# Decay factors by a transpose, a DRAM scratch and broadcast loads; a product on four quarters; a new order of finer stages; fp16 V in the recurrence

### What does this kernel compute?

```python
# x: (32, 256, 128), adj: (32, 256, 256); four layers, each on the layer norm of x
x = x + L0_gnn(layernorm(x), adj)      # relu(x W_upd + mean over neighbours of x W_msg + bias)
x = x + L0_ffn(layernorm(x))           # soft slices of the nodes -> 64 states -> _hydra -> back to the nodes
x = x + L1_gnn(layernorm(x), adj)      # masked attention, elu
x = x + L1_ffn(layernorm(x))           # recurrence over 256 steps
# _hydra (8 heads, 64 states, 64 wide), forward and on the flipped sequence:
dt = softplus(dt + dt_bias)
dA = exp(dt * -exp(A_log))             # the decay factor of each step and head
h = h * dA_t + dBx_t                   # ys = h C, scanned over 64 steps
yg = (y + x_og * skip) * silu(z)
yg = yg * rsqrt(mean(yg ** 2) + 1e-5) * norm_w
ot = yg @ hy_out_w.T                   # then spread to the nodes by the slice weights, and @ out_w.T
# recurrence, one step:
i, o = sigmoid(xi_t + h @ V_i), sigmoid(xo_t + h @ V_o)
g = tanh(xg_t + h @ V_c)
c = h * c + i * g
h = o * tanh(c)
```

### Which lines change?

In `graphs`, the exponents (`DT_A`, 128x16) are transposed by TensorE, the exponential makes a 16x128 tile of them, and one DMA stores that to a DRAM scratch whose lines have 65 places per head, the first of them zero. Two broadcast DMAs load a line to 64 partitions each; the scans read this tile, the backward one with a negative step. The mask products on GpSimd and the block matmuls for the decay are gone. The product with the last weights runs as 16 matmuls of 64x64x128 instead of 8 of 128x128x128 with zeros in half of the weights. Long stages are cut into several, two new groups of signals (`dt`, `gate`) are made, and every engine has a new order. In `recurrence`, the low part of h is multiplied by one fp16 copy of V (clamped to the fp16 range) instead of two bf16 parts, and the addition of the output and the aggregate of the layer norm move to other steps.

```diff
@@ ORDER (the other engines likewise) @@
     "tensor": """
-        hyd.out+ hyd.squares+ slc.pooled1+ hyd.token_rows+ slc.states+ hyd.add+ slc.statesT+ slc.sharesT+
-        hyd.project_bc slc.norm att.norm hyd.project_x slc.logits0 gnn.norm att.bilinear slc.logits1 gnn.hidden0
-        att.values0 att.values1 att.logits0 att.logits1 slc.logits2 hyd.decay_bw gnn.hidden1 slc.logits3 hyd.cb
-        hyd.transpose gnn.messages0 hyd.decay_fw hyd.project_z att.weights0 att.weights1 slc.pooled0
-        gnn.messages1 hyd.y att.out""",
+        hyd.out+ hyd.squares+ slc.pooled1+ hyd.token_rows+ slc.states+ hyd.add+ slc.statesT+ slc.sharesT0+
+        hyd.project_bc hyd.project_x0 slc.sharesT1+ hyd.project_x1 slc.sharesT2+ slc.sharesT3+ hyd.project_x2
+        slc.norm att.norm hyd.project_x3 slc.logits0 att.bilinear dt.turn gnn.norm slc.logits1 att.values0
+        att.values1 att.logits0 gate.project0 gnn.hidden0 slc.logits2 gnn.hidden1 hyd.cb att.logits1 slc.logits3
+        gate.project1 gnn.messages0 att.weights0 gate.project2 gate.project3 hyd.transpose slc.pooled0
+        att.weights1 gnn.messages1 hyd.y att.out""",
@@ graphs, sync @@
+                def store_decay(i):
+                    if isinstance(i, int) and i == 0:
+                        sp.wait_ge(decay_cleared, 16)
+                    sp.wait_ge(*s["dt_act"].at("decay", i))
+                    lines = decay_dram[bass.ds(i, 1), :, 0:2 * H * LINE].rearrange("o b (k t) -> k (o b) t", t=LINE)
+                    sp.dma_start(lines[:, :, 1:LINE], decay_row[:].rearrange("k (b t) -> k b t", b=2)).then_inc(decay_stored, 16)
+
+                def load_decay(i):
+                    sp.wait_ge(decay_stored, i * 16 + 16)
+                    if started(i - 1):
+                        sp.wait_ge(*s["hyd_dve"].at("scan_fw", i - 1))
+                    for b in range(2):
+                        sp.dma_start(dec[b * 64:(b + 1) * 64, :], decay_lines[bass.ds(2 * i + b, 1)].to_broadcast([64, DECAY_LINE])
+                                     ).then_inc(decay_loaded, 16)
@@ graphs, vector @@
                     def stage(i):
-                        dve.wait_ge(*s["hyd_pool"].at(f"starts_{way}", i))
-                        dve.wait_ge(*s["hyd_pe"].at(f"decay_{way}", i))
+                        dve.wait_ge(*s["dt_pool"].at(f"starts_{way}", i))
+                        dve.wait_ge(decay_loaded, i * 32 + 32)
+
                         line = seed[:, e].rearrange("p h t -> p (h t)")
-                        V.tensor_tensor_scan(out=line, data0=bank[5 - e][:, :], data1=line, initial=0.0, op0=ALU.mult, op1=ALU.add
+                        factors = dec[:, 2 * H * LINE:H * LINE:-1] if e else dec[:, 0:H * LINE]
+                        V.tensor_tensor_scan(out=line, data0=factors, data1=line, initial=0.0, op0=ALU.mult, op1=ALU.add
                                              ).then_inc(*hyd.give(f"scan_{way}"))
@@ graphs, scalar @@
                 def hyd_decay(i):
-                    act.wait_ge(*s["hyd_dve"].at("dt_a", i))
-                    if started(i - 1):
-                        act.wait_ge(*s["hyd_pool"].at("decay_fw", i - 1))
-                    S.activation(DECAY, DT_A, ACT.Exp).then_inc(*hyd.give("decay"))
+                    act.wait_ge(*s["dt_pe"].at("dt_turned", i))
+                    if started(i - 1):
+                        act.wait_ge(decay_stored, i * 16)
+                    S.activation(decay_row[:], bank[6][0:2 * H, 384:512], ACT.Exp).then_inc(*delta.give("decay"))
@@ graphs, tensor @@
+                def hyd_turn_dt(i):
+                    pe.wait_ge(*s["hyd_dve"].at("bc_tap0", i))
+                    pe.wait_ge(*s["dt_dve"].at("dt_a", i))
+                    T.transpose(bank[6][0:2 * H, 384:512], DT_A, ident).then_inc(*delta.give("dt_turned"))
+
-                def hyd_decay(e, way):
...
-                        T.matmul(bank[5 - e][:, :], w["block"], rep[:, e].rearrange("p h t -> p (h t)"), start=True, stop=True
-                                 ).then_inc(*hyd.give(f"decay_{way}"))
...
-                def hyd_z(i):
-                    pe.wait_ge(*s["hyd_dve"].at("scan_bw", i))
-                    project(bank[4], range(KT)).then_inc(*hyd.give("z"))
+                def hyd_z(j):
+                    def stage(i):
+                        if j == 0:
+                            if started(i - 1):
+                                pe.wait_ge(*s["hyd_dve"].at("x", i - 1))
+                            pe.wait_ge(*s["hyd_pe"].at("bc_dt", i))
+                        last = project(bank[4], (j,))
+                        if j == KT - 1:
+                            last.then_inc(*gate.give("z"))
+                    return stage
@@ graphs, tensor, hyd_token_rows @@
-                    for b in range(2):
-                        for m in range(KT):
-                            last = T.matmul(bank[5 + b][:, m * 128:(m + 1) * 128], outb[:, m, b, :], w["fin"][:, m, :], start=True, stop=True)
-                        last.then_inc(*hyd.give(f"token_rows{b}"))
+                    pe.nop(nofuse=True)
+
+                    for m in range(KT):
+                        for b in range(2):
+                            for e in range(2):
+                                side = (e + b) % 2
+                                last = T.matmul(bank[5 + b][side * 64:(side + 1) * 64, m * 128:(m + 1) * 128],
+                                                outT[e * 64:(e + 1) * 64, m, b, :], w["fin"][e * 64:(e + 1) * 64, m, :], start=True, stop=True)
+                    last.then_inc(*hyd.give("token_rows"))
@@ recurrence, vector @@
                 def stats_of(c, q, turn):
                     dve.wait_ge(loaded[q], (turn + 1) * 16)
                     V.bn_stats(stats[:, q, :], x_in[:, q, :]).then_inc(*rin.give("stats"))
+
+                def var_of(c, q):
                     dve.wait_ge(*rin.at("stats", c))
                     dve.nop(nofuse=True)
                     V.bn_aggr(moments[:, q, :], stats[:, q, :]).then_inc(*rin.give("moments"))
-
-                def var_of(c, q):
...
-                        if k == 1 and exists(c - 1):
+                        if k == 0 and exists(c - 1):
                             add_out(c - 1, (q - 1) % Q)
@@ recurrence, tensor, one step @@
-                        for part, (name, shares) in enumerate((("h_high", (0, 1, 2)), ("h_low", (0, 1)))):
...
+                        for g in range(3):
+                            for share in range(3):
+                                T.matmul(gates[q % 2][g][:, k * B:(k + 1) * B], w["v"][:, share, g * F:(g + 1) * F],
+                                         h_parts[:, 0, :], start=False, stop=True, skip_group_check=True)
+                        if exists(before[1]):
+                            pe.wait_ge(*s["rec_dve"].at(f"h_low{before[0]}", before[1]))
+                        for g, gate in enumerate("igo"):
+                            T.matmul(gates[q % 2][g][:, k * B:(k + 1) * B], w["v_near"][:, g * F:(g + 1) * F],
+                                     h_parts[:, 1, :], start=False, stop=True, skip_group_check=True).then_inc(*rec.give(f"{gate}{k}"))
```

More of the change, by code:

```diff
@@ L105 @@
     "slc_pool": ["rstd"] + [f"shares{n}" for n in range(TP)],
[L106 to L113, removed]
+    "hyd_pe": ["bc_dt", "x", "cb_skip", "xT", "y", "out", "square_sum", "token_rows", "x_added"],
+    "hyd_act": ["conv_bc", "tanh_bc", "conv_x", "tanh_x", "cb", "xT", "squares", "out", "spread0", "spread1"],
+    "hyd_dve": ["bc_tap1", "bc_tap0", "silu_bc", "x_tap1", "x_tap0", "silu_x", "scan_bw", "skip", "scan_fw", "mix_fw", "mix",
+                "gated", "mean_square", "x"],
+    "hyd_pool": ["x_bias", "skip_diag", "mix_bw", "mix_diag", "squares_half", "squares_sum", "rms"],
+    "gate_pe": ["z"],
+    "gate_act": ["z_tanh"],
+    "gate_dve": ["z_gate"],
+    "dt_pe": ["dt_turned"],
+    "dt_act": ["exp_dt", "decay"],
+    "dt_dve": ["dt_raw", "dt_neg", "dt_den", "dt_inv", "dt_s", "dt_s2"] + [f"series{k}" for k in range(SERIES)] + ["dt_log", "dt", "dt_a"],
+    "dt_pool": ["starts_bw", "starts_fw"],
     "att_pe": ["rowsT", "bilinear", "values0", "values1", "logits0", "logits1", "weightsT0", "weightsT1", "out"],
@@ L154 @@
-        gnn.messages1 hyd.y att.out""",
-    "scalar": """
[L156 to L160, removed]
@@ new lines @@
+        hyd.project_bc hyd.project_x0 slc.sharesT1+ hyd.project_x1 slc.sharesT2+ slc.sharesT3+ hyd.project_x2
[3 more added lines that the diff above has]
+        att.weights1 gnn.messages1 hyd.y att.out""",
+    "scalar": """
+        hyd.transpose+ att.exp1+ att.weights0+ att.weights1+ slc.logits3+ hyd.gated+ hyd.out+ slc.pooled0+
+        slc.pooled1+ att.elu+ hyd.spread0+ hyd.spread1+ slc.statesT+ hyd.conv_bc slc.sharesT0+ dt.exp
+        slc.sharesT1+ slc.sharesT2+ slc.sharesT3+ slc.norm att.norm hyd.activate_bc gnn.adjacency hyd.conv_x
+        dt.decay att.bilinear gnn.norm slc.logits0 att.values0 att.values1 hyd.activate_x att.logits0
```

(81 more changed lines are left out.)

192 lines of the change are left out of this document (104 added, 88 removed).

### Where does the old version spend its time?

One profiled execution on the slowest core, in us unless ns is written; L12 is line 12 of the kernel. 1 busy time (PEld: TensorE's weight loads), 2 busy tenths in 40 slices (PEclk: granted clock), 3 DMA queues, 4 the chain that ended last, 5 costly groups with the idle time before them and its releaser, 6 DMA issues. The chain is left out here.

```text
span 1327.4 us, 34832 instructions
## 1 busy us (share of the span) xinstructions
PE 1148.1 (86%) x10705; PEld 880.7 (66%) x10705; DVE 942.1 (71%) x3723; ACT 553.0 (42%) x1899; POOL 349.5 (26%) x379
## 2 busy tenths in 40 slices
PE   5589999999999999999999998478888888888886
PEld 2358778878878878877887887255555555555554
DVE  1477898898888888889889765256666666666665
ACT  0144554455455454445445444233333333333333
POOL 1134433434443443343343433000000000000000
PEclk9999999999999999999999999789999999999999
DMA  8210011001101101101100000000000000000000
GB/s 264 77 33 1 8 34 40 31 9 40 40 0 40 40 0 40 40 4 36 40 30 10 25 25 25 13 16 18 20 20 16 20 20 16 20 20 16 20 20 13
DMA packets 52503, 39.63 MB, mean 30 GB/s; under 512 B 5095, under 2 KB 49259, under 8 KB 52460
## 3 DMA queue, kind: packets, MB, share of 16 engines
q1 hardware_dynamic: 46564, 30.95, 7.7%
q10 hardware_dynamic: 5896, 8.15, 2.0%
HBM read 30.70 MB, written 8.39 MB: 29 GB/s over the span
## 5 line engine op out<-in xcount | busy, mean ns | idle before, releaser
L1698 PEld LDWEIGHTS bank<-h_parts,v_rec 128*128 128x128 bf16 x3840 | 129.9, 96 | 187.3 <-DVE h_parts L1571 178.0
L1698 PE MATMUL bank<-h_parts,v_rec 128*128 128x32 f16 x3840 | 164.4, 178 | 89.9 <-DVE h_parts L1571 89.9
L1680 PE MATMUL bank<-v_rec 128*128 128x384 bf16 x759 | 165.5, 327 | 0.0
L1643 POOL TENSOR_TENSOR rstd<-var,root 128x1 f32<-128x1 f32 x64 | 34.7, 542 | 412.5 <-DVE var L1538 412.5
L1281 PEld LDWEIGHTS bank<-statesT,w_in 128*128 128x128 f32 x1152 | 134.7, 193 | 8.2 <-issue 8.0
L1616 ACT ACTIVATE factor<-bank 128x32 f32<-128x32 f32 x256 | 51.7, 202 | 209.4 <-PE bank L1698 209.4
L1281 PE MATMUL bank<-statesT,w_in 128*128 128x128 f32 x1152 | 137.4, 276 | 0.0
L1565 DVE TENSOR_TENSOR_SCAN cell<-factor,addend 128x64 f32<-128x64 f32 x256 | 74.7, 292 | 86.0 <-ACT addend L1618 72.2
L1115 POOL TENSOR_TENSOR shares<-expo,ssum 128x512 f32<-128x512 f32 x64 | 70.1, 1096 | 155.9 <-DVE ssum L663 155.9
L1571 DVE TENSOR_TENSOR h_parts<-o_gate,tanh_c 128x32 f16<-128x32 f32 x256 | 49.2, 192 | 76.1 <-ACT tanh_c L1622 76.1
L1622 ACT ACTIVATE tanh_c<-cell 128x32 f32<-128x32 f32 x256 | 58.8, 230 | 79.6 <-DVE cell L1565 79.6
(11 more groups left out here) (227 smaller groups left out, 2575.6 us busy)
## 6 DMA issues: line engine op xcount, KB each, us to landing
adj_a<-in_adj SPq DMA_DIRECT2D x16, 512.0 KB, 3.8
adj_t<-in_adj SPq DMA_DIRECT2D x16, 512.0 KB, 4.5
x_scratch<-X SPq DMA_DIRECT2D x32, 128.0 KB, 1.9
x_in<-x_scratch SPq DMA_DIRECT2D x64, 64.0 KB, 1.8
out<-x_out SPq DMA_DIRECT2D x64, 64.0 KB
w_in<-in_in_wT ACTq DMA_DIRECT2D x1, 2336.0 KB, 14.0
w_out<-in_hy_out_wT ACTq DMA_DIRECT2D x1, 1024.0 KB, 12.2
consts<-in_consts SPq DMA_DIRECT2D x1, 352.0 KB
```

The source lines that it names most:

```text
L1680: T.matmul(bank[6][:, C:4 * C], w["v"][:, 0, 0:F], w["v"][:, n, :], start=True, stop=True)
L1698: last = T.matmul(gates[q % 2][g][:, k * B:(k + 1) * B], w["v"][:, share, g * F:(g + 1) * F], h_parts[:, part, :], start=False, stop=True, ...
```

### How fast was the old version?

| | before |
|---|---|
| median of 3 runs | 1333.43 us |
| the profiled execution: time / span | 1329.19 / 1327.4 us |
| mean granted TensorE clock | 0.986 |
| busy: TensorE, its weight loads, VectorE, ScalarE, GpSimd | 1148.1, 880.7, 942.1, 553.0, 349.5 us |
| graphs / recurrence, by the work in them | about 60 to 860 / 860 to 1327 us |
| bytes moved by DMA | 39.63 MB |
| store of x to its scratch / load from it, issue to landing | 1.9 / 1.8 us |

### What was predicted before the run?

The prediction took TensorE's work to bound the graphs and a chain of dependent steps the recurrence. From 1333.4 us it took 33 for the graphs and 20 for the recurrence, giving 1280 us, range 1260 to 1304.

### What happened to the run time?

Faster: a run takes 3.1% less time than it did.

| | before | after |
|---|---|---|
| median | 1332.78 us (4 runs) | 1291.22 us (4 runs, 1290.38 to 1293.28) |
| ratio to before, 95% interval | | 0.9691 [0.9674, 0.9708] |
| profiled execution: time / span | 1329.19 / 1327.4 us | 1290.61 / 1288.8 us |
| mean granted TensorE clock | 0.986 | 0.981 |

A forecast was written before the change was run, and what follows sets the result against it.

The forecast's parts named there:

- TensorE sets the length of a turn, not VectorE: In the graphs, TensorE, busy 96.8 of 100 us against VectorE's 85, was said to set the length of a turn.
- The saving in a full turn: In each turn of the graphs, 1.9 - 0.24 + 0.7 = 2.4 us were to be saved on TensorE.
- The decay products: In each turn of the graphs, removing the two decay products from TensorE was to save 17.1 / 9 = 1.9 us.
- the quarters: Last product of a turn, as 16 matmuls on array quarters: 1.2 us instead of 1.94, a gain of 0.7.
- The transpose: In each turn of the graphs, one added TensorE transpose was to cost about 0.24 us, the price of one 128x128 matmul.
- Two divisions by nine turns: Graphs: 400 us were taken as nine turns of about 44.4 us; decay products were priced at 17.1 / 9 = 1.9 us.
- The saving multiplied by 16 pairs: Graphs: 2.4 us a turn made 38 us over 16 pairs, 33 counted because a fuller VectorE lets some waits through.
- The rival, two DMAs in series that come too late: Graphs: decay factors' two DMAs, some 2 us each, make scans over 4 us late; near 1345 us; chance of slower 0.05.
- One product fewer behind the low part of h: Recurrence: the first gate needs one product fewer, estimated at 36 ns a step, 9 us over 256 steps.
- The aggregate's 0.18 us once a chunk: Recurrence, second step of a chunk: moving the 0.18 us aggregate later and the addition earlier returns 64 x 0.18 = 11 us.
- The two terms of the recurrence: Recurrence: 9 us from one product fewer and 11 us from the moved aggregate and addition, together 20 us.

### Why was the prediction right, and why it was 11 us too generous?

The main cause of the measured outcome is less work on TensorE in the graphs, where it is the full engine. Taking the two decay products off and running the last product on quarters shortened a full turn from 47.94 to 45.81 us, 27.9 us over 13 turns. With the work of the two decay products put back alone, the turn was 47.53 us; with the last product whole as well, 48.09 us, as long as before. The second cause is the recurrence, 14.9 us shorter: 11.2 came back when VectorE's addition and aggregate stood in the same step again, and 5.0 when the low part of h was again multiplied by two parts of V.

Point by point:

- **TensorE sets the length of a turn, not VectorE.** Right. VectorE was busy 88 of 100 us after the change, and yet two added products lengthened the turn by 1.72 us.
- **The saving in a full turn, predicted 2.4 us, of which some 2.06 would get through.** Measured 2.13. The decay products were put at 1.9 us and were worth 1.72, the quarters were put at 0.7 and were worth 0.56. The transpose was put at 0.24; it was not put to the test by itself, but with TensorE's other products as before, it and the new order together made the turn 0.15 us longer. The busy time of the last product fell by more than the turn, from 1.94 to 1.10 us; why 0.28 us of that did not reach the turn was not measured. The new order did take away 12.9 us of TensorE's waits in 400 us, but it brought 13.4 us of others.
- **Two divisions by nine turns were wrong, and luck kept the sum near.** The prediction read a turn of 44.4 us from a count of records, where nine bursts stand in a window of eight turns and a part; the turn was 47.94. And the 32 records of the decay products, two for each product and two products a turn, are eight turns' worth: 17.1 / 8 = 2.14 us of busy time a turn, not 1.9. Two such products are worth 1.72 us of a turn, so the wrong quotient was nearer than the right one.
- **The saving multiplied by 16 pairs, 38 us, of which 33 were counted because a fuller VectorE would let waits through.** This step failed. The graphs gave 23.7 (the first scan of the recurrence at 843.8 us instead of 867.5). VectorE was not the reason: in the full turns TensorE was busy 96.8 of 100 us before and 96.5 after. Only 13 turns are set by TensorE. The last two took 86.4 us against 86.0 before, and 85.7 even with the decay products' work put back; the stretch behind the last output product took 50.4 us in both kernels. In the last two turns TensorE's busy time fell from 81.2 to 76.8 us, and its wait for the exponentials of the attention, which come from VectorE by way of ScalarE, grew from 0.4 to 4.6 us: the saving turned into a wait. The granted clock was lower there as well, 0.96 on the mean against 0.98, that is, the engine had 1.2 instead of 2.4 GHz for a larger part of the time. That is at most the smaller part of it: another run with the same graphs had 0.98 in its last two turns, and they took 85.5 us.
- **Nothing was counted for the start.** The graphs' first output product came 3.6 us later, and the cast that the first load of the adjacency feeds 3.0 us later. The new zeroing of the DRAM scratch stood ahead of that load and waited for the memsets, which held the load back by 1.6 us; the weights' preparation ended 1.1 us later than before. With the zeroing moved behind the loads, the load was issued with the first memset again, the cast was 2.7 us earlier and the span 2.7 us shorter, in one execution of each; the timed medians (1289.4 and 1291.2 us) do not separate them. The start also varies by itself: in six traces of kernels that keep the zeroing in front, the first output product came between 108.9 and 116.4 us.
- **The rival, two DMAs in series that come too late.** It did not happen. The store took 1.4 us from issue to landing and the load of a line 3.9, where the prediction had 2 for each; but the factors were waited for in two turns only, 2.1 us together, and in all others they were there before the scan. The Trainium skill, DMA: Bandwidth & Descriptors, Rules for kernel authors, advises to issue a DMA early and wait on its semaphore late. This order does so, and the trace agrees, with 2.1 us of waits in 16 turns.
- **One product fewer behind the low part of h, predicted 36 ns a step, 9 us.** The mechanism was right, the term mis-sized: with two parts of V put back for the low part a step was 22 ns longer, and the recurrence 5.0 us. The prediction bounded the distance of two products by a burst of 15 (0.64 us) over their number, 43 ns, but the burst holds the wait for the low part and the latency of the last product. In the trace after, nine weight loads take 0.29 us with one of them at 96 ns, so they start 24 ns apart. The Trainium skill, TensorE: Matmul & The Clock Gate, Back-to-back issue gap, gives an issue floor of about 25 ns for products of up to 64 columns; by that rule 256 steps give 6.4 us, an estimate. The trace agrees with the floor by its 24 ns between two starts.
- **The aggregate's 0.18 us once a chunk, 11 us.** The size was right: with both instructions back in the second step, that step was 1.911 us against 1.715, and the recurrence 11.2 us longer. But it did not take the move of the aggregate. With the aggregate alone back, the recurrence took 440.5 us against 440.3. Addition, statistics and aggregate together overran the start of the scan; statistics and aggregate alone end 0.02 us ahead of it. Whether moving the aggregate alone would have done as well was not run.
- **The two terms of the recurrence, added up to 20 us.** They overlap a little: with VectorE's work in the second step, that step lasts 1.91 us with either set of products (1.911 and 1.910), so there the fp16 copy gives nothing. It then saves 3.7 us (451.5 against 455.2) and not 5.0, and 11.2 + 3.7 is the 14.9 us that the recurrence gained.

### What carries over to other kernels?

Multiply the saving of a stage by the turns in which that engine is really the full one. In this software pipeline the last turns were set by waits for other engines once TensorE had less to do, and the saving returned nothing there, though TensorE had been busy 94 of 100 us in them before: a high busy share does not promise that the next microsecond saved counts. Price a product in a burst by the distance between two starts, not by the burst's length over its number. Treat several small instructions ahead of a critical one as a sum: here taking one of three away was enough. A new helper transfer at the start of a queue can delay the first load that the whole kernel waits for; look at who stands ahead of it.

### What did the runs show of the hardware that was not expected?

- A broadcast load of one 4 KB line from DRAM to 64 partitions (261 KB) took 3.9 us from issue to landing, as long as the 512 KB load of the adjacency (3.7 us), while the small store of the 16x128 tile took 1.4.
- Sixteen fp32 products of 64x64x128 on quarters took 1.10 us, where four at a time at the price of a whole one (1.94 / 8 = 0.243 us) would take 0.97: they overlap nearly fully.
- The first load of the adjacency (512 KB) took 4.4 us when it was issued at 36.88 us, 3.9 us at 34.71, and 8.0 us at 30.25, where the loads of the weights were still landing: issued 6.6 us earlier, it landed only 3.0 us earlier.
